# The last self attention of a decoder: three pairs of banks in turn for scores and row maxima

**Profiler page.** One profiled execution on the slowest core, in us unless ns is written; L12 is line 12 of the kernel. 1 busy time (PEld: TensorE's weight loads), 2 busy tenths in 40 slices (PEclk: granted clock), 3 DMA queues, 4 the chain that ended last, 5 costly groups with the idle time before them and its releaser, 6 DMA issues. The chain is left out here.

```text
span 3201.6 us, 49434 instructions
## 1 busy us (share of the span) xinstructions
PE 2876.9 (90%) x18742; PEld 1952.4 (61%) x18742; DVE 1945.4 (61%) x3120; ACT 1462.8 (46%) x2409; POOL 1214.1 (38%) x1003
## 2 busy tenths in 40 slices
PE   7879999999999989999998796899687888788977
PEld 6745555555555548888884565899565565444455
DVE  5656676676666754224227775555547758777575
ACT  4324444444444444324324273666433635355664
POOL 0136666666666750000005341566134412222232
PEclk9979999999999989999999797999798999799989
DMA  3000000000000002111100004777300000000010
GB/s 99 17 1 1 1 1 1 1 1 1 1 1 1 1 16 60 53 33 53 53 15 32 22 1 159 208 198 198 108 1 11 10 11 1 2 1 1 1 34 27
DMA packets 108692, 115.06 MB, mean 36 GB/s; under 512 B 13875, under 2 KB 93773, under 8 KB 108461
## 3 DMA queue, kind: packets, MB, share of 16 engines
q1 hardware_dynamic: 94733, 98.18, 9.8%
q0 software_dynamic: 7488, 9.48, 1.7%
q10 hardware_dynamic: 6240, 4.26, 0.4%
HBM read 101.34 MB, written 11.47 MB: 35 GB/s over the span
## 5 line engine op out<-in xcount | busy, mean ns | idle before, releaser
L838 POOL TENSOR_TENSOR ws<-ws 128x512 f32<-128x512 f32 (+1 forms) x448 | 571.0, 1298 | 205.7 <-ACT ws L964 205.5
L1022 DVE TENSOR_REDUCE mxa<-ps 128x1 f32<-128x512 f32 x512 | 329.2, 684 | 288.8 <-PE ps L884 288.6
L964 ACT ACTIVATE ws<-ps 128x512 f32<-128x512 f32 x512 | 277.9, 594 | 278.6 <-PE ps L859 254.0
L872 PE MATMUL ps<-ws,v 128*64 128x512 f32 (+1 forms) x1152 | 311.5, 619 | 0.0
L3780 ACT ACTIVATE pT<-ps 128x1024 f32<-128x1024 f32 (+1 forms) x192 | 154.2, 811 | 117.3 <-PE ps L3695 116.8
L1221 POOL TENSOR_TENSOR x<-x,ys 128x256 f32<-128x256 f32 x16 | 11.8, 739 | 505.8 <-DVE ys L1432 505.8
L3793 DVE TENSOR_REDUCE mx<-ps 128x2 f32<-128x1024 f32 (+1 forms) x192 | 174.0, 950 | 33.4 <-PE ps L3681 29.3
L1876 POOL TENSOR_TENSOR e<-e,sm 128x1232 f32<-128x1232 f32 x48 | 107.9, 2249 | 170.6 <-DVE sm L2146 170.6
L2606 DVE TENSOR_TENSOR w_lo<-w2a,w_hi 128x2048 fp32r<-128x2048 f32 x39 | 89.4, 2293 | 101.5 <-ACT w_hi L2493 101.5
L2405 PE MATMUL ps<-xT,w1r 128*128 128x128 f32 x1248 | 147.8, 277 | 0.0
L2405 PEld LDWEIGHTS ps<-xT,w1r 128*128 128x128 f32 x1248 | 144.6, 194 | 0.0
(11 more groups left out here) (545 smaller groups left out, 7385.9 us busy)
## 6 DMA issues: line engine op xcount, KB each, us to landing
w1r<-in_f_w SPq DMA_DIRECT2D x39, 1024.0 KB, 5.3
w_raw<-in_c_h SPq DMA_DIRECT2D x32, 512.0 KB, 3.7
w2a<-in_f_w SPq DMA_DIRECT2D x8, 1024.0 KB, 13.0
w_raw<-in_c_w SPq DMA_DIRECT2D x32, 128.0 KB, 2.2
x<-in_x SPq DMA_DIRECT2D x1, 2048.0 KB, 8.5
moe_rows<-rowbuf ACTq DMA_DIRECT2D x4, 512.0 KB, 8.5
moe_acc<-x ACTq DMA_DIRECT2D x1, 2048.0 KB, 8.0
x<-moe_acc SPq DMA_DIRECT2D x4, 512.0 KB, 5.5
```

Of the source, the lines that this page charges most:

```text
L838: pool.tensor_tensor(now[0:r, :], now[0:r, :], pf[0:r, n % RING, a, :], ALU.add).then_inc(added.sem, 1)
L872: ins = pe.matmul(g.bk(3)[SIDE[a], :], v[0:r, u // 2 % 2, t, u % 2 * P + a * HD:u % 2 * P + (a + 1) * HD], pf[0:r, n % RING, a, :], start= ...
L964: act.activation(pf[0:r, n % RING, a, :], g.bk(bk.bank[f"s{n}_{a}"])[0:r, :], ACT.Exp, bias=bias)\
L1022: dve.tensor_reduce(mxa[:, q % 2, half, a, j:j + 1], g.bk(4 + a), AXX, ALU.max).then_inc(bk.release(f"m{q}_{i}_{a}"), 1)
```

**Old kernel.**

| what | before |
|---|---|
| median of three runs | 3205.28 us |
| profiled execution | 3203.33 us |
| its span | 3201.6 us |
| TensorE matmuls busy, whole span | 2876.9 us (90%) |
| VectorE busy, whole span | 1945.4 us (61%) |
| ScalarE busy, whole span | 1462.8 us (46%) |
| scores (L3695), TensorE idle before them until the Exp had read the banks | 103.5 us |
| Exp (L3780), ScalarE idle before it until the scores were there | 116.8 us |
| reductions of the maxima (L3793), VectorE busy and idle before | 174.0 us, 33.4 us |

**Reference program.**

```python
# per batch and head; q is (1024, 16), k is (1024, 16), v is (1024, 16)
s = q @ k.T + causal_mask            # -1e30 above the diagonal
m = s.max(axis=-1, keepdims=True)    # "maxima"
p = np.exp((s - m) * 16 ** -0.5)     # "scores", then Exp
o = (p @ v) / p.sum(axis=-1, keepdims=True)   # "values"; a column of ones in v gives the sum
y = o @ W_O                          # added to x
```

**Modification.** One cycle of three pairs of banks (4, 0, 2) is dealt out to all fills in the order: first scores of step n+1, first maxima, second maxima, second scores of step n+1. TensorE's order becomes: first scores of step n+1, first maxima, values of step n, second maxima, second scores of step n+1, odd turns. In the last item the two score fills still follow each other ahead of the values, with the three pairs in turn.

```diff
-        score_bank = lambda n, pr: 2 * pr if every[n][0] == NI - 1 else 0
-        pair = lambda it, m: (4, 0, 2)[m % 3] if (it, m) in early else (4, 2)[m % 2]
-        fills += [(f"m{it}_{m}", pair(it, m)) for it, m in early + [p for n in every for p in maxima_in(*n)]]
-        fills += [(f"s{n}_{pr}", score_bank(n, pr)) for n in range(len(every)) for pr in range(2)] + [(f"o{it}_{cc}", 6) for it in range(NI) for cc in range(2)]
+        turning, pair_of = itertools.cycle((4, 0, 2)), {}
+        for p in early:
+            pair_of["m", *p] = next(turning)
+        pair_of["s", 0, 0], pair_of["s", 0, 1] = next(turning), next(turning)
+        for n, (it, s) in enumerate(every):
+            if n + 1 < len(every):
+                pair_of["s", n + 1, 0] = next(turning)
+            for p in maxima_in(it, s):
+                pair_of["m", *p] = next(turning)
+            if n + 1 < len(every):
+                pair_of["s", n + 1, 1] = next(turning)
+        score_bank = lambda n, pr: pair_of["s", n, pr]
+        pair = lambda it, m: pair_of["m", it, m]
+        fills += [("{}{}_{}".format(*name), b0) for name, b0 in pair_of.items()] + [(f"o{it}_{cc}", 6) for it in range(NI) for cc in range(2)]
...
                 for n, (it, s) in enumerate(every):
                     beside = maxima_in(it, s)
-                    for p in beside:
-                        maxima(*p)
                     if n + 1 < len(every):
                         scores(n + 1, 0)
                         if it == NI - 1:
                             scores(n + 1, 1)
+                    for p in beside[:1]:
+                        maxima(*p)
                     values(n)
+                    for p in beside[1:]:
+                        maxima(*p)
                     if n + 1 < len(every) and it < NI - 1:
                         scores(n + 1, 1)
```

More of the change, by code:

```diff
@@ L1 @@
+import itertools
 import numpy as np
```

**After the run.** About level: a run takes 0.15% more time than it did.

| | before | after |
|---|---|---|
| median of 20 runs each | 3205.31 us | 3209.88 us |
| range | 3202.87 to 3210.68 us | 3205.49 to 3218.27 us |
| profiled execution | 3203.33 us | 3206.24 us |
| its span | 3201.6 us | 3204.5 us |

The ratio of after to before is 1.0015, with a 95% interval of 1.0009 to 1.0021: the kernel became slower by about 4.6 us, where 10 us less had been forecast.

The account below looks back on a forecast made before the run. No engine was full; the TensorE–ScalarE exchange in one pair of score banks set a step. Over twelve steps, 34.7 us per item against 36.2, 1.5 us over seven items, 10 us: 3195 us, 3188 to 3204 in 8 cases of 10.

Parts of the forecast that it names:

- one of two exchanges with ScalarE goes away: Full steps: two turns between TensorE and ScalarE in one pair of score banks make 3.24 us; the change removes one.
- A full step at 2.95 us: VectorE's loop in a full step: 2.35 us of reductions and about 0.6 us until the next fill, 2.95 us.
- The four full transitions: Four steps of an item's twelve, each forecast to save about 0.2 to 0.3 us.
- ScalarE's, 2.8 us: Full step between second Exp ends: semaphore 0.1, values 0.9, maxima 0.25, scores 0.55, Exp 1.02, together 2.8 us.
- Steps behind a long idle time of ScalarE: Steps such as the first full one, after 1.23 us idle: save 0.5 to 0.8 us, maxima no longer ahead of scores.
- Triangle steps lose 0.1 to 0.4 us each: Steps with a triangle: values wait for GpSimd's 0.41 us, second scores wait behind them; loss 0.1 to 0.4 us each.
- The last item gains little: Last item: already has two pairs and 18.9 us of ScalarE in 26, so a third pair gives little.
- The strongest counter case: Triangle steps 0.5 us longer, full steps still 3.2 us, about 3213 us; slower by over 0.2% had chance 0.08.

**Why the prediction was wrong.**

One loop was missing from the prediction, and that loop sets the full step; the steps with a triangle were entered too cheaply. Its terms for the exchange with ScalarE and for the last item held. The kernel became slower because the second maxima had been put behind the values in TensorE's order, and the first maxima of the next step, which stand ahead of the next values, take their pair of banks.

**That one of two exchanges with ScalarE goes away: right.** The idle time of TensorE's matmuls ahead of scores until an Exp had read fell from 21.3 to 1.2 us (with the idle time of the weight loads added, from 103.5 to 1.2 us). With the shared turns alone, in the old order of TensorE, the kernel took 3190.43 us, 15 us less than before. The sharing is a gain.

**A full step at 2.95 us, "until the next fill is there": the step that failed.** It took VectorE's loop as two reductions and one filling time, and TensorE as free to make that fill whenever VectorE was done. But TensorE works in order, and the second maxima had been put behind the values, which take 1.00 us. The loop that sets the step goes through both engines: values 1.00, until the reduction begins 0.55, the reduction with its signal 1.28, first maxima into the same pair and on to the next values 0.43: 3.26 us, for 3.24 us before. The four full transitions that were to save 0.2 to 0.3 us each saved nothing. This is the main cause of the measured outcome, and three results show it. With the old order restored around the same turns, a full step takes 3.05 us and the kernel 19.5 us less than after the change. With reductions that read half as much, a full step after the change falls from 3.25 to 2.94 us and an item from 36.72 to 35.48 us, under the 36.13 us of before; in the kernel before, the same cut leaves a full step at 3.24 us and the item at 36.13 us. And with the values moved ahead of both maxima, the full step is again 3.25 us, since then the first scores take the pair of a fill of maxima that stands behind the values, and the kernel takes 3232.27 us. The two lengths that the prediction did write down were only a little short: VectorE's, 2.95 us, is 3.05 us with the turns alone, and ScalarE's, 2.8 us, is 2.94 us with the reductions halved after the change.

The Trainium skill, in "PSUM — Partial Sum Buffer", section "Engine vs sequencer instructions", says that matmuls start and complete in program order. The traces agree: where the first maxima waited 0.86 us for a reduction, until 2855.57 us, the values behind them were issued 0.43 us later, at 2856.00 us, and so it is in the next full step (2858.83 and 2859.26 us).

**Steps behind a long idle time of ScalarE save 0.5 to 0.8 us: right in kind, at the low edge.** Steps 3 and 11 of an item went from 3.64 to 3.17 and from 3.41 to 2.85 us, 0.47 and 0.56 us.

**Triangle steps lose 0.1 to 0.4 us each, since the values wait for GpSimd and the second scores wait behind the values: the right chain, but priced too low in the sum.** The two dearest lost 0.54 us each, two others 0.25 and 0.29 us, two nothing, 1.6 us in all. Six steps at 0.1 to 0.4 us are 0.6 to 2.4 us; the forecast of 34.7 us per item has room for about 0.9. The runs show two parts. With the reductions halved after the change, the dearest step takes 3.32 us, 0.41 us more than before, and its values wait 0.34 us for GpSimd: the second scores begin 1.43 us behind the values' start there, and 0.99 us before the change, as the second maxima and their mask now stand between the two. With the new order and the old banks the same step is 0.47 us longer than before. The loop through the full reduction, 1.00 + 0.67 + 1.28 + 0.50 = 3.45 us, adds the other 0.12 us. Over an item, halving the reductions gives back 0.3 of the 1.6 us. The rest goes with the new order: with it and the old banks the triangle steps of an item lose 1.6 us as well, with the shared turns and the old order 0.2 us.

**The last item gains little: right.** At full clock it took 21.9 us after the change, and 22.4 us in the old order and turns with half reads, whose last item has no maxima beside it; the profile of before has 23.5 us there, with a clock of 0.86 in a part of it.

**The sum.** 34.7 us per item were forecast, 36.72 came, 2.0 us more. The full steps account for 1.0 us of that, the triangle steps (1.6 us of loss in place of about 0.9) for 0.7 us, steps 3 and 11 (1.0 us of gain in place of about 1.3) for 0.3 us. With the middle of each of its own terms, 1.0 and 1.3 us of gain and 1.5 us of loss, the prediction would have come to 0.8 us per item and not 1.5, and to about 3200 us; that is still a gain. The strongest counter case named a part of the loop, "values behind triangle, first maxima and VectorE's reading", for the triangle steps, and had the full steps at 3.2 us, but gave it as the less likely one.

**The rest of the 4.6 us.** In the two profiled executions the span is 2.9 us longer after the change. Items 1 to 5 (of 0 to 7), at full clock in both, are 2.9 us longer together and item 6 another 1.4 us; the start, the first and the last item and what lies behind the stage come to 1.4 us less (1.8 less, 2.7 more, 1.6 less, 0.6 less), and in these the half clock lies differently. What is left up to the median's 4.6 us goes with the granted clock: of the first 20 executions after the change, the eleven with a mean clock of 0.945 or 0.946 took 3205.5 to 3210.1 us, the eight at 0.942 or 0.943 took 3211.6 to 3218.3 us. In a later execution of 3213.5 us TensorE stayed at 0.50, its level of 1.2 GHz, about 3.5 us longer at the start of the steps, and of the 7.2 us that it took more than the profiled execution, 4.8 us came behind the stage that the change touches. That the change itself lets this happen more often was not tested; executions before the change reach 3212.8 us too. With the new order and the old banks, the clock fell inside the stage as well, and an item of 38.4 us took 41.5 us.

**What to carry to other kernels.**

When buffers are dealt out in turn to fills of several readers, write down for each fill which earlier fill it takes the buffer from, and where the long piece of work of the in-order engine stands between the two. If a fill ahead of the long piece takes its buffer from a fill behind the long piece of the step before, then long piece, reader and both fills are one loop, and nothing else that is overlapped makes it shorter; its length is 1.00 + 0.55 + the reader with its signal + 0.43 us here, 3.26 us with a reduction of 1.23 us and 3.04 us with an Exp of 1.02 us as the reader. And look at what a fill moved behind the long piece now delays: the second scores began 0.44 us later here, and four of the six steps with a triangle, whose next values wait for them by way of Exp and zeroing, took 0.2 to 0.4 us more even with a short reduction. Change turns and order one at a time: here the turns alone were worth 15 us, the order alone cost 28 us, and together they showed as a loss of only 4.6 us.

**What the runs showed of the hardware.**

The granted clock was the surprise. Before and after the change it stayed at 1.00, TensorE's level of 2.4 GHz, from the second item to the seventh. In the two kernels whose undisturbed items take 38.4 us (the new order with the old banks) and 38.9 us (the shared turns with the values ahead of both maxima), single items had stretches at 0.50, one item each with a mean of 0.90 and 0.89, and took 1.4 to 3.3 us more. The second of these, in the view of stretches:

```profile
2929.46:2971.66 42.20, 35.41 (x288) 17.22 (x289) 26.14 (x35) 20.16 (x27) 7.93 (x18) 0.89 0.01 1
```

In undisturbed items of these two the matmuls were busy 31.1 of 38.4 us and 31.6 of 38.9 us, before and after the change 32.0 of 36.1 us and 31.4 of 36.7 us. That these idle times are why the clock fell was not tested. The new order with the old banks cost 28 us in all, though its waits explain only seven times 2.3 us, 16 us; its first seven items together are another 11 us above seven times 38.4 us, nearly all of it in items that have stretches at half clock.
